# Second products with the weights' high and low halves side by side in one PSUM bank

## The edit

The high half of the features is multiplied with both halves of the weights at once, into 512 columns of bank 1; the low half is multiplied with the high weights into the first 256 columns. The second 256 columns (the cross part) are added to the second half of the residual by VectorE, in place, ahead of `middle` and `result`. So bank 1's own columns move from 136:392 to 0:256, the turned `hw` of layer 0 moves to another bank, and the second half of `b_product` and the residual adds wait for the new semaphore `crossed`. Tile 0 of layer 0 keeps its unsplit product. The schedule of the last steps gets the same adds.

```diff
@@ -64,6 +64,7 @@
 HI, LO = 0, 1
 DH = D // 2
 OUT = slice(AR, AR + DH)
+MAIN = slice(0, DH)
 SPLITS = [(HI, HI), (HI, LO), (LO, HI)]
 LAST = TILES - 1
 LOOP_FROM = 3
@@ -164,7 +165,7 @@
         ps_out = [ctx.enter_context(nc.psum_tensor(f"ps_out{y}", [P, 2, 512], F32)) for y in range(2)]
         att = ps_mix[:, 1, ATT:ATT + 4 * E].rearrange("p (a e) -> p a e", e=E)
         att_s = ps_mix[:, 1, ATT + 4 * E:ATT + 4 * E + 4]
-        ps_hwT = [ps_out[0][:, 1, 0:P], ps_t0[:, 0:P]]
+        ps_hwT = [ps_t0[:, P:2 * P], ps_t0[:, 0:P]]
 
 
         l_wa, l_wb, l_lb, l_bias = ([sem(f"l_{n}{y}") for y in range(2)] for n in ("wa", "wb", "lb", "bias"))
...
@@ -213,9 +214,13 @@
                     step(t + j, lambda k: True)
             at(LAST - 1)
 
-        def turned(y, t):
-
-            return ps_hwT[1] if isinstance(t, int) and t in (0, LAST) else ps_hwT[y]
+        def halves_of(out):
+
+            bank = out[:, :, :].rearrange("p b x -> p (b x)")
+            return bank[:, AR:AR + 2 * (512 - AR)].rearrange("p (h x) -> p h x", h=2)[:, :, 0:DH]
+
+        def cross_of(out):
+            return out[:, 1, DH:2 * DH]
 
         def out_banks(y, t):
 
@@ -398,7 +403,7 @@
             def second_product_0(ks):
                 pe.wait_ge(l_wb[0], 16)
                 for k in ks:
-                    last = mm(ps_out[0][:, 1, OUT], y_first[:, k, :], wb_raw[0][:, k, :],
+                    last = mm(ps_out[0][:, 1, MAIN], y_first[:, k, :], wb_raw[0][:, k, :],
                               start=(k == 0), stop=False, skip_group_check=True)
                 if k == KT - 1:
                     last.then_inc(s["base"][0], 1)
@@ -432,22 +437,23 @@
                 if isinstance(t, int) and t == 1 - y:
                     pe.wait_ge(wb_hi[y], 1)
                     pe.wait_ge(wb_lo[y], 1)
-                for n, (dp, wp) in enumerate(SPLITS):
-                    if dp == LO and before_low:
-                        before_low()
-                    for k in range(KT):
-                        last = mm(out_banks(y, t)[:, 1, OUT], features(y, t, dp)[:, k, :], wb[y][:, wp, k, :],
-                                  start=(n == 0 and k == 0), stop=False, skip_group_check=True)
+                both = out_banks(y, t)[:, 1, :].rearrange("p (w x) -> p w x", w=2)
+                for k in range(KT):
+                    mm(both, features(y, t, HI)[:, k, :], wb[y][:, :, k, :],
+                       start=(k == 0), stop=False, skip_group_check=True)
+                if before_low:
+                    before_low()
+                for k in range(KT):
+                    last = mm(out_banks(y, t)[:, 1, MAIN], features(y, t, LO)[:, k, :], wb[y][:, HI, k, :],
+                              start=False, stop=False, skip_group_check=True)
                 last.then_inc(s["base"][y], 1)
 
             def turn_hw(y, t):
 
                 pe.wait_ge(s["hw"][y], t + 1)
-                if y == 1 and isinstance(t, int) and t == 0:
-                    pe.wait_ge(sums_ready, 2)
-                mm(turned(y, t), hw[y][:, :], ident, is_transpose=True,
-                   start=(y == 1 or isinstance(t, int) and t in (0, LAST)), stop=True,
-                   skip_group_check=True).then_inc(s["hwt"][y], 1)
+                if y == 0 and isinstance(t, int) and t == 1:
+                    pe.wait_ge(sums_ready, 1)
+                mm(ps_hwT[y], hw[y][:, :], ident, is_transpose=True, start=True, stop=True, skip_group_check=True).then_inc(s["hwt"][y], 1)
 
             def b_product(y, t):
 
@@ -455,11 +461,13 @@
                     pe.wait_ge(lb_hi[y], 1)
                     pe.wait_ge(lb_lo[y], 1)
                 pe.wait_ge(s["hwh"][y], t + 1)
-                for half in range(2):
+                for half, columns in enumerate((OUT, MAIN)):
+                    if half == 1:
+                        need(pe, s["crossed"][y], t + y)
                     for n, (dp, wp) in enumerate(SPLITS):
                         if half == 0 and dp == LO:
                             pe.wait_ge(s["hwl"][y], t + 1)
-                        last = mm(out_banks(y, t)[:, half, OUT], hwT[y][dp][:, :],
+                        last = mm(out_banks(y, t)[:, half, columns], hwT[y][dp][:, :],
                                   lb_w[y][:, wp, half * DH:(half + 1) * DH],
                                   start=False, stop=(n == len(SPLITS) - 1), skip_group_check=True)
                     if half == 0 and y == 1 and isinstance(t, int) and t == LAST:
...
@@ -857,37 +865,53 @@
 
             def turned_hw(y, t):
                 dve.wait_ge(s["hwh"][y], t + 1)
-                low(hwT[y][LO][:, :], turned(y, t), hwT[y][HI][:, :].bitcast(F32)).then_inc(s["hwl"][y], 1)
+                low(hwT[y][LO][:, :], ps_hwT[y], hwT[y][HI][:, :].bitcast(F32)).then_inc(s["hwl"][y], 1)
 
             def halves(features):
                 return features[:, :].rearrange("p (h d) -> p h d", h=2)
 
+            def add_cross(y, t, residual, formed):
+
+                dve.wait_ge(s["base"][y], t + 1)
+                dve.wait_ge(formed, t + 1)
+                v.tensor_tensor(residual[:, DH:D], cross_of(out_banks(y, t)), residual[:, DH:D],
+                                ALU.add).then_inc(s["crossed"][y], 1)
+
             def result(t, residual=x1b):
                 dve.wait_ge(s["b"][1], t + 1)
-                dve.wait_ge(s["x1b"], t + 1)
+                dve.wait_ge(s["crossed"][1], t + 1)
                 need(dve, stored, t * 16)
-                v.tensor_tensor(halves(res), ps_out[1][:, :, OUT], halves(residual), ALU.add).then_inc(s["out"], 1)
+                v.tensor_tensor(halves(res), halves_of(ps_out[1]), halves(residual), ALU.add).then_inc(s["out"], 1)
 
             def last_result():
-                dve.wait_ge(s["x1b"], LAST + 1)
+                dve.wait_ge(s["crossed"][1], LAST + 1)
                 for half in range(2):
                     if half == 0:
                         dve.wait_ge(last_half, 1)
                     else:
                         dve.wait_ge(s["b"][1], LAST + 1)
-                    v.tensor_tensor(halves(res_last)[:, half, :], out_banks(1, LAST)[:, half, OUT],
+                    v.tensor_tensor(halves(res_last)[:, half, :], halves_of(out_banks(1, LAST))[:, half, :],
                                     halves(base_bias)[:, half, :], ALU.add).then_inc(s["out"], 1)
+
+            def add_cross_0(t):
+
+                dve.wait_ge(s["base"][0], t + 1)
+                dve.wait_ge(s["xb"], t + 1)
+                v.tensor_tensor(xb[:, DH:D], cross_of(ps_out[0]), xb[:, DH:D], ALU.add).then_inc(s["crossed"][0], 1)
 
             def middle(t):
                 dve.wait_ge(s["b"][0], t + 1)
-                dve.wait_ge(s["xb"], t + 1)
+                if isinstance(t, int) and t == 0:
+                    dve.wait_ge(s["xb"], 1)
+                else:
+                    dve.wait_ge(s["crossed"][0], t)
 
                 need(dve, s["mix"], t)
                 if isinstance(t, int) and t == 1:
                     dve.wait_ge(s["bb"], 1)
                 else:
                     need(dve, s["x1b"], t)
-                v.tensor_tensor(halves(x1), ps_out[0][:, :, OUT], halves(xb), ALU.add).then_inc(s["x1"], 1)
+                v.tensor_tensor(halves(x1), halves_of(ps_out[0]), halves(xb), ALU.add).then_inc(s["x1"], 1)
 
             def with_bias(dst, quarters, the_bias):
 
@@ -928,6 +952,7 @@
             def step(t, has):
                 choose(0, t)
                 if has(-2):
+                    add_cross(1, t - 2, x1b, s["x1b"])
                     turned_hw(1, t - 2)
                 turned1(t - 1)
                 if has(-2):
@@ -935,6 +960,7 @@
                 gate(0, t)
                 if has(2):
                     conv_out(t + 2)
+                add_cross_0(t)
                 turned_hw(0, t)
                 choose(1, t - 1)
                 middle(t)
...
@@ -978,21 +1005,25 @@
             stages(dve, step)
 
             choose(0, LAST)
+            add_cross(1, LAST - 2, x1b, s["x1b"])
             turned_hw(1, LAST - 2)
             gate(0, LAST)
             turned1(LAST - 1)
+            add_cross_0(LAST)
             turned_hw(0, LAST)
             result(LAST - 2)
             middle(LAST)
             choose(1, LAST - 1)
             turned1(LAST)
             gate(1, LAST - 1)
+            add_cross(1, LAST - 1, x1b_last, s["x1b"])
             turned_hw(1, LAST - 1)
             choose(1, LAST)
             add_mixing_bias(LAST, out_banks(1, LAST), slice(0, ER)).then_inc(bias_added, 1)
             dve.wait_ge(bias_added, 1)
             gate(1, LAST)
             result(LAST - 1, x1b_last)
+            add_cross(1, LAST, base_bias, s["x1b"])
             turned_hw(1, LAST)
             last_result()
```

(5 more changed lines are left out.)

## What the kernel has to compute

```python
def ffn(xf, W_base, b_base, W_router, A, B):     # 4096 rows of 512
    base = xf @ W_base.T + b_base
    w = softmax_of_top_2(xf @ W_router.T)        # over 8 experts
    h = einsum('td,erd->ter', xf, A)             # rank 16
    return base + einsum('ter,te,eor->to', h, w, B) * 2
...
x = x + ffn0(conv(x, cond, side))
x = x + ffn1(mix(x, cond))
```

## Where the time went without the edit

| what | value |
|---|---|
| median of 3 runs | 381.44 us |
| span of the profiled execution | 379.7 us |
| PE busy | 369.9 us, 97% |
| weight loads (PEld) busy | 361.5 us, 95% |
| VectorE (DVE) busy | 205.7 us, 54% |
| ScalarE (ACT) / GpSimd (POOL) busy | 33% / 46% |
| second product, L439 | 756 matmuls of 128x256, 103.0 us busy |
| granted TensorE clock at L439, 100 to 350 us | 1.00 |

### One profiled run, no edit

How to read it: one execution, slowest core, us unless ns; L and a number is a source line. 1 busy time by engine, 2 the same in 40 slices (tenths; PEclk the granted TensorE clock), 3 DMA queues, 4 the chain that set the end, 5 groups by cost and what they waited for, 6 DMA issues and landing times.

```text
span 379.7 us, 8431 instructions
## 1 busy us (share of the span) xinstructions
PE 369.9 (97%) x2649; PEld 361.5 (95%) x2649; DVE 205.7 (54%) x834; ACT 125.3 (33%) x372; POOL 173.2 (46%) x144
## 2 busy tenths in 40 slices
PE   7969999999999999999999999999999999999996
PEld 5569999999999999999999999999999999999995
DVE  3547655556455555645555554555555454555545
ACT  2544333233233323323332332333233233223331
POOL 5247643543453454355345435534543553454450
PEclk9969999999999999999999999999999999999999
DMA  8938445443434434343453434344333434433101
GB/s 270 390 131 228 146 125 154 128 125 116 146 124 124 152 124 117 123 147 124 124 152 124 115 120 148 127 124 151 125 120 115 143 128 129 150 126 110 55 29 56
DMA packets 41051, 51.91 MB, mean 137 GB/s; under 512 B 7184, under 2 KB 23344, under 8 KB 41040
## 3 DMA queue, kind: packets, MB, share of 16 engines
q1 hardware_dynamic: 40368, 51.26, 42.4%
q10 hardware_dynamic: 672, 0.52, 0.4%
HBM read 34.70 MB, written 17.06 MB: 136 GB/s over the span
## 4 chain that ended last, share of the span: by engine, by line
PE 94%; DMA 4%; DVE 1%; ACT 0%; issue 0%; SPq 0%; DVEq 0%; ACTq 0%
PE ps_out L425 36%; PE ps_out L439 24%; PE ps_out L462 12%; PE ps_conv L378 8%; PE ps_mix L476 8%; PE ps_conv L383 4%; DMA y_scratch<-y 2%; DMA x_first<-in_x_phase 1%; PE ps_t L448 1%; PE ps_out L448 1%; DVE y_first L909 0%; ACT mix_nat L598 0%; DVE y_first L895 0%; DVE y L895 0%; PE ps_t L523 0%
## 5 line engine op out<-in xcount | busy, mean ns | idle before, releaser
L425 PE MATMUL ps_out<-wa,yT 128*128 128x392 f32 x756 | 154.7, 352 | 0.0
L425 PEld LDWEIGHTS ps_out<-wa,yT 128*128 128x128 f32 x756 | 130.8, 189 | 1.9
L439 PE MATMUL ps_out<-wb,yT 128*128 128x256 f32 x756 | 103.0, 286 | 0.0
L439 PEld LDWEIGHTS ps_out<-wb,yT 128*128 128x128 f32 x756 | 94.4, 189 | 0.0
L1006 POOL TENSOR_TENSOR yT<-y_raw,yT 128x512 fp32r<-128x512 f32 x31 | 40.0, 1292 | 95.6 <-ACT yT L598 95.6
L1017 POOL TENSOR_TENSOR base_bias<-passed,bias 128x512 f32<-128x512 f32 x31 | 40.0, 1291 | 91.5 <-ACT passed L649 91.5
L462 PE MATMUL ps_out<-lb_w,hwT 128*128 128x256 f32 x384 | 57.2, 285 | 4.1 <-ACT hwT L598 4.1
L462 PEld LDWEIGHTS ps_out<-lb_w,hwT 128*128 128x128 f32 x384 | 52.6, 190 | 4.8 <-issue 4.1
L1012 POOL TENSOR_TENSOR xb<-x_tok,bias 128x512 f32<-128x512 f32 x32 | 41.7, 1303 | 3.2 <-DMA bias<-in_bias 3.2
L598 ACT ACTIVATE hwT<-ps_t 128x128 fp32r<-128x128 f32 x34 | 9.5, 278 | 101.8 <-PE ps_t L448 101.8
L833 DVE MAX8 top<-ps_out 128x8 f32<-128x8 f32 x64 | 10.9, 170 | 57.9 <-issue 56.6
(11 more groups left out here) (101 smaller groups left out, 341.0 us busy)
## 6 DMA issues: line engine op xcount, KB each, us to landing
x_raw<-in_x_phase SPq DMA_DIRECT2D x30, 384.0 KB, 3.1
x_tok<-in_x_tok SPq DMA_DIRECT2D x32, 256.0 KB, 2.6
out<-res SPq DMA_DIRECT2D x31, 256.0 KB, 2.0
y_scratch<-y SPq DMA_DIRECT2D x30, 256.0 KB, 2.2
y_raw<-y_scratch SPq DMA_DIRECT2D x30, 256.0 KB, 2.6
wa_raw<-in_wa SPq DMA_DIRECT2D x2, 784.0 KB, 8.4
wb_raw<-in_wb SPq DMA_DIRECT2D x2, 512.0 KB, 8.5
x_first<-in_x_phase SPq DMA_DIRECT2D x2, 384.0 KB, 6.8
```

The source lines that it names most:

```text
L425: last = mm(out_banks(y, t)[:, 0, 0:AR + DH], features(y, t, dp)[:, k, :], wa[y][:, wp, k, :], start=(n == 0 and k == 0), stop=(n == len(S ...
L439: last = mm(out_banks(y, t)[:, 1, OUT], features(y, t, dp)[:, k, :], wb[y][:, wp, k, :], start=(n == 0 and k == 0), stop=False, skip_group ...
```

## A guess before measuring

TensorE, 97% busy, was taken to bound the steady stages; 62 products at -0.024 to +0.020 us gave -1.5 to +1.2 us, with about -0.8 us chosen and adds mostly hidden: 380.6 us, range 378.8 to 382.2 us.

## Timing with the edit

New time over old: 1.0017, so close to no change.

The changed kernel takes 382.29 us (median of 20 runs, 381.61 to 382.87), the kernel before 381.61 us in the runs beside it (20 runs, 381.00 to 382.65). The ratio is 1.0017, 95% interval 1.0009 to 1.0025: slower by about 0.65 us. The profiled execution took 382.19 us, with a span of 380.4 us against 379.7 us. The change touches 63 second products, 31 of layer 0 and 32 of layer 1 (252 matmuls of 512 columns, four each), and VectorE got 63 adds; the prediction and the expectations count 62, which moves no conclusion.

The account below looks back on a forecast made before the run.

Parts of the forecast that it names:

- The price of a 512-column matmul: In the second products: 0.232 to 0.243 us each, four replacing eight of 0.119 us, so -0.024 to +0.020 us a product.
- The length of the add: VectorE's 128x256 add out of PSUM: estimated at 0.42 us, between 0.29 us for 128 columns and 0.69 us for 512.
- They fall into idle stretches: VectorE's 62 adds fit idle times of 0.88 and 0.64 us ahead of the hwT subtractions, so matmuls should not move.
- The tail has the same add once, at most 0.2 us: In the tail, one add while TensorE and ScalarE turn hw, costing at most 0.2 us.
- If the second product gets shorter, the matmuls wait for VectorE: Layer 1: little can be won, as x1 ends at 205.34 us and the next layer-0 weight load starts at 205.39 us.
- The strongest way to slower: A 512-column matmul with its moving rows in two pieces costs 0.25 us, giving 383 us; slower had chance 0.20.

## Afterwards

### Why the prediction was wrong

It forecast 380.6 us, faster by 0.8 us, with a range to 382.2 us; the kernel got slower by 0.17% (interval 0.09 to 0.25%), to 382.29 us. The main cause is the place of VectorE's new add at the two ends of the program. There it stands directly ahead of the subtraction that forms `hwT`, with no idle time that it can use, and TensorE's low-rank product waits for that subtraction. The last stretch, from the first product of tile 30 on, grew from 29.9 to 31.1 us, which takes back the 1.1 us or so won in the middle; the start lost some tenths more, 0.7 us in one pair of executions. With the old product put back at five places of the two ends, and the new one left in 58 of 63, the kernel took 0.9977 of the time before (0.9966 to 0.9988).

- **The price of a 512-column matmul: right.** It was put at 0.232 to 0.243 us from the pace of 256 and 392 columns; it is 0.233 us at a granted clock of 1.00 (2.4 GHz). A second product went from 1.43 to 1.41 us, inside the forecast of -0.024 to +0.020 us. Over 21 steps of the middle, two products each, the chain got 0.91 us shorter (232.49 for 233.40): 0.022 us a product. Some 0.2 us of it may not belong to the wide products, since with the old products and the rest of the change the stretch took 233.19 us. At 0.02 us a product all 63 would save about 1.3 us, an estimate; the 0.8 us forecast was a choice inside the range, and less than that. The Trainium skill, "TensorE: Matmul & The Clock Gate", section "Wait — 56ns, not 53.3ns?", gives a back-to-back matmul as its columns at 2.4 GHz plus about 2.5 ns, 215.7 ns for 512. These fp32r matmuls take 233 ns for 512 and 119 ns for 256, more than that rule's figures, and the measurement decides. By the rule's fixed cost alone, an estimate, four matmuls fewer would save 0.010 us a product; 0.02 us was measured.
- **The length of the add: right.** Estimated at 0.42 us, measured at 0.41 to 0.42 us.
- **"They fall into idle stretches": the step that failed.** The idle times of 0.88 and 0.64 us ahead of the `hwT` subtractions were read from one step in the middle and used for all products, 62 by its count and 63 in fact. For the loop it held: with the adds alone on top of the old products, its 21 steps took 233.19 us for 233.40. At the ends the order of work is another, and less of TensorE's work stands between the turning of `hw` and the low-rank product: in the last two steps the mixing product alone stands there for layer 1, and the low-rank product starts 0.92 us after the turning, where it is about 1.55 us in the loop. In the profile before, the subtractions of layer 1 in tiles 28 and 29 have no idle time ahead of them (352.82 and 362.63 us, each right behind the choice of experts), and the add pushed them back. In the last tile of layer 0 there is 0.69 us of it, but the add can't use it: it waits for the second product, and that ends as the low-rank product begins. TensorE lost 0.31, 0.32, 0.51 and 0.11 us at four low-rank products of the end. Adds of 8 columns instead of 256 brought the last stretch back to 30.2 us.
- **"The tail has the same add once, at most 0.2 us": mis-sized.** For the very last low-rank product that holds (1.17 us for 1.06). But the last stretch has the add four times on TensorE's path, and there they cost 1.2 us.
- **The start was left out.** At tile 2 the add follows a convolution result that itself came late, and the low-rank product takes 0.93 us to the next product for 0.72. At tile 1 the add waits for `xb`, which GpSimd had formed only at 36.55 us, since it formed another sum first and each took over 2 us. VectorE works its instructions in program order, so the subtraction started at 37.00 us, although ScalarE's half of `hwT` had been ready since 35.96 us. With the old product back at tiles 1 and 2 alone, an execution with the same granted clock between 24 and 30 us (0.72 against 0.73) was 0.68 us shorter up to tile 5. The stall of tile 1 appears where TensorE gets there early (granted clock of 0.72 to 0.73 from 24 to 30 us); in three executions that had the add and a clock of 0.58 to 0.59 there, it was absent. How often an execution has it stays open; forming `xb` earlier on GpSimd gave 1.0012 (0.9998 to 1.0026) of the time before against 1.0017, which doesn't tell.
- **"If the second product gets shorter, the matmuls wait for VectorE": not seen.** This was said of the first product of layer 0, which waits for x1 behind the second product of layer 1. That second product gained 0.02 us like the other, and the next began as soon as it ended (205.61 us).
- **The strongest way to slower named the wrong term.** It put the risk into a dearer 512-column matmul (0.25 us, 383 us in all). Its sum was off too: four such matmuls for 0.952 us are 0.048 us a product, 3 us in all, which gives 384.4 us. The time did come out slower, but the 512-column matmul took 0.233 us; TensorE lost its time waiting for VectorE.

The difference of the two profiled spans (380.4 and 379.7 us) adds up as follows: +0.55 us at the start, ahead of the first wide product and the first add, +0.04 from there to tile 5, -0.91 from tile 5 to 26, -0.17 from tile 26 to 30, and +1.2 to the end, 0.7 us together. The +0.55 us can't be put down to the change: the kernels that share this part reached the low-rank product of tile 0 anywhere between 22.73 and 24.15 us, the one with five old products put back at the time of the kernel before (22.73 us). So for the 0.65 us between the medians the runs give this account: about -1.1 in the middle, +1.2 at the end, and for the start what is left, about 0.55. Only the first two are sized well.

### What to carry to other kernels

An instruction put into an in-order engine is free only where that engine idles in every place it is put, so read the idle time in the prologue and the drain as well as in the steady loop: with a gain of 0.02 us a product, 57 good places were outweighed by six bad ones. Where the new instruction stands in the way, keep the old form in the first and last tiles, which here gave 0.9977 of the time before instead of 1.0017. Putting an add that isn't urgent behind the work that another engine waits for is the other way, but no run here tried it; in this kernel the second half of the low-rank product itself waits for the add (`crossed`), so that wait would have to move too. And an add that waits for a third engine (here for `xb` of GpSimd) makes everything behind it on its engine wait as well.

### What the runs showed of the hardware

- The pace of fp32r matmuls at a granted clock of 1.00 was nearly proportional to the columns: 0.119 us for 256, 0.179 to 0.185 us for 392, 0.233 us for 512. Four of 512 columns took 0.02 us less than eight of 256.
- GpSimd's add of 128x512 (`xb`) took 2.27 us at the start of the changed kernel, where VectorE subtracted the weights' halves with two SBUF inputs until 35.41 us, and 1.28 us in the tail. With `xb` of tile 1 formed ahead of the other sum, `xb`, now ahead of those subtractions, took 1.27 us, and the other sum, now beside them, 2.00 us (1.28 us in the kernel before). The Trainium skill, "GPSIMD Engine Reference", section "1. Specifications", says that the two engines share their SBUF interfaces and contend where VectorE has two SBUF inputs; these traces agree (1.27 us ahead of the subtractions, 2.00 to 2.27 us beside them).
- Executions began at different paces, though the work up to there is the same. The first six matmuls, on zeros, agree within 0.01 us, but the low-rank product of tile 0 started between 22.73 and 24.15 us over the eight profiles, and the granted clock from 24 to 30 us was 0.58 to 0.73. That is as much as the effect under study, so the stretches were compared one by one.
